# Select matrices of the first layer made by ScalarE as Relu(1 - |column - row|) instead of VectorE's comparisons

## The chip, the cores and the metric

The kernel runs on one core of one Trainium2 chip. The metric is the device time of that core in microseconds (us), from launch to end; lower is better. Two layers of a graph network are computed in one launch, in float32.

## What is computed

There are 4096 nodes with 128 features each and a 4096 x 4096 matrix of zeros and ones that is nearly empty (some 8000 ones). The first layer is graph attention with four heads, the second a graph convolution; each is added to its input and normalised by row.

```python
Wh = (H @ W.T).reshape(n, HEADS, D_K)
e = score_l[:, :, None] + score_r.T[None, :, :]
e = where(e >= 0, e, 0.2 * e);  e = where(A + I > 0, e, -inf)
out = einsum('nhm,mhd->nhd', softmax(e, axis=2), Wh)      # first layer, then elu
x = layernorm(x + elu(out))
A2 = A + 2 I;  dis = rsqrt(sum(A2, axis=1))
x = layernorm(x + relu((A2 * dis[:, None] * dis[None, :]) @ x @ W1.T + b))
```

## The kernel before

The matrix is cut into 8 panels of 512 rows (four tiles of 128). Panels come over DMA in 8 loads of 1 MB each (L351, queue of SyncE) into a ring of 8 buffers, so a panel's load k can start when the same part of the panel before has been packed. TensorE packs each load into 16-bit words (L401), ScalarE copies a panel's words out of PSUM (`words`, L626), and VectorE finds the places of the ones in them (`find`, from L811, MAX8). The ones of a panel become a list of up to 9 x 128 edges, sorted by row; 9 is the number of chunks. For each chunk of edges the kernel keeps the row each edge belongs to (`edge_data[..., ROW]`), the features of its other end, gathered from DRAM by GpSimd (L364), and a select matrix: `select[edge, column]` is 1 where the column is the edge's row. TensorE sums the weighted, gathered rows into their rows by multiplying them with the select matrices (`add_up`, L484).

Work is staged in turns of one panel, q = 0 to 9, and every engine has its order written out by hand. In turn q:

- VectorE runs `find(q)`, `place(q)` (L888), `attend(q - 2)` (L1002 to L1016), `index(q)` (L898 to L923), and then, interleaved step by step, `moment(q - 2)` (L1026 to L1049), `scores(q - 1)`, `weigh(q - 1)` (L939 to L984) and four of the nine comparisons of `selects(q)` (all at L334, in the helper `choose`). The other five stand between the steps of `find(q + 1)`, or of `attend` in turn 8. Each `yield` is a place at which the interleaving moves to the next part; `settle()` makes VectorE wait for its own marked instructions.
- ScalarE runs `distances(q)` (L641, four Abs), the copy of the edge data (L689), `elu_exp(q - 2)` (L653), `root_var(q - 2)` (L658, L660), the copy of the starts (L697), `count_words(q)` (L632), `root_degree(q)` (L646, L648), the Exp of the scores (L702), `words(q + 1)` (L626), and last `scale_out(q - 2)` and `hide(q - 2)` (L668, L678).
- TensorE mixes the eight packs of panel q + 1 with the small products of panel q and ends with `add_up(q - 1)`. In turn 8 it waits for `judge()` of VectorE (L1058 to L1066), runs 14 products that only keep its clock up (L492) and then turns the scores.

The chunks 0, 7 and 8 serve one tile of rows (128 columns), the other six serve two (256 columns), 1920 columns in all; the buffer has 9 x 256 = 2304.

When the eighth panel's normalised rows are stored, GpSimd gathers the edges' rows again for the second layer (72 indirect DMAs, L375), each panel is summed on TensorE with select matrices of its own (made by VectorE at the same L334 from `all_row`), and the results are stored.

Of the kernel before, what the change touches and what calls it, by code (L numbers as in the profile page):

```python
# [5 lines left out]
ALU = mybir.AluOpType  # L6
ACT = mybir.ActivationFunctionType
# [136 lines left out]

def some(part, steps):

    for _ in range(steps):
        yield next(part, None)


def some_now(part, steps):

    for _ in range(steps):
        next(part, None)


def sparse_path(nc, flag, table_rows, scaled_rows, consts, line, x_rows, x_cols, adj_cols, w0, w0_t, a_l, a_r, w1_t,
# [4 lines left out]
    with ExitStack() as ctx:  # L162
# [16 lines left out]
        ones_w = sb("ones_w", [P, P], BF16)  # L179
        eps = sb("eps", [P, 3])  # L180
        w0_sb = sb("w0_sb", [D, D])
# [61 lines left out]

        select = sb("select", [P, 2, CHUNKS, SPAN * P])
        best = sb("best", [P, CHUNKS + 2, HEADS])
        so_far = sb("so_far", [SEGS, LONG])
# [18 lines left out]
        agg_cols = sb("agg_cols", [P, ROWS])  # L265
        result = sb("result", [P, 2, TILES, D])
        bad = sb("bad", [P, 3 * BLOCKS + 2 * PANELS])
# [36 lines left out]
        vec_score, vec_weight = sem("vec_score"), sem("vec_weight")  # L304
        select_ready = sem("select_ready")
        best_ready, best_turned, scanned, seg_back = (sem("best_ready"), sem("best_turned"), sem("scanned"),
# [74 lines left out]
        def _(pe):  # L381
# [93 lines left out]
            def add_up(q):  # L475

                half = q % 2
                pe.wait_ge(select_ready, CHUNKS * (q + 1))
                wait(pe, att_ready, q)
                for j in range(TILES):  # L480

                    pe.wait_ge(weighted, CHUNKS // BATCH * q + (WINDOW[j][1] - 1) // BATCH + 1)
                    for c in range(*WINDOW[j]):
                        ins = nc.tensor.matmul(att_out[:, j // 2, j % 2, :], lhsT=select_cols(half, c, j),  # L484
                                               rhs=gathered[:, half, c, :],
                                               start=(c == WINDOW[j][0]), stop=(c == WINDOW[j][1] - 1))
                ins.then_inc(att_summed, 1)
# [29 lines left out]

            pe.wait_ge(set_up, 6)
            pe.wait_ge(code_ready, 1)
# [71 lines left out]
        def _(act):  # L591
# [26 lines left out]
            act.wait_ge(line_saved, 4)  # L618
            act.wait_ge(set_up, 6)

# [41 lines left out]
            def scale_out(q):  # L662
# [4 lines left out]
                for j in range(TILES):  # L667
# [5 lines left out]
                              scaled[:, half, :, :].rearrange("p j d -> p (j d)")).then_inc(scaled_stored[half], 16)  # L673

            def hide(q):

                for j in range(TILES):
                    nc.scalar.activation(hidden[:, TILES * q + j, :], att[:, q % 2, j, :], ACT.Identity,  # L678
                                         scale=rstd[:, j:j + 1], bias=off_mean[:, j:j + 1]).then_inc(hidden_ready, 1)

            words(0)
            for q in range(PANELS + 2):
# [7 lines left out]
                if q >= 2:  # L690
                    elu_exp(q - 2)
                    root_var(q - 2)
                if q < PANELS:
# [6 lines left out]
                if 1 <= q <= PANELS:  # L700
                    act.wait_ge(score_ready, q)
                    nc.scalar.activation(prob[:], score[:], ACT.Exp).then_inc(score_exp, 1)  # L702
                if q + 1 < PANELS:
                    words(q + 1)
# [40 lines left out]
        def _(dve):  # L745
# [8 lines left out]
            nc.vector.memset(eps[:, 1:2], 2.0).then_inc(set_up, 1)  # L754
            nc.vector.memset(eps[:, 2:3], 0.5 - UNIT).then_inc(set_up, 1)
            mark, settle = running(dve, vec_setup)
            mark(nc.vector.memset(ones_low[:], 1.0))
# [134 lines left out]
            def index(q):  # L892
# [29 lines left out]
                                                    op0=ALU.add, op1=ALU.not_equal),  # L922
                     nc.vector.tensor_copy(all_row[:, q, :], data[:, :, ROW]))  # L923
                yield
                settle()

            def selects(q):
                for c in range(CHUNKS):
                    choose(nc.vector, select[:, q % 2, c, :], c, edge_data[:, q % 2, c, ROW:ROW + 1], select_ready)
                    yield  # L930

# [135 lines left out]

            chosen = iter(())
            for q in range(PANELS + 2):

                normed = moment(q - 2) if q >= 2 else iter(())
                scored = in_turn(scores(q - 1), weigh(q - 1)) if 1 <= q <= PANELS else iter(())
                if q < PANELS:
                    alternate(find(q), chosen)
                    place(q)
                    if q >= 2:
                        alternate(attend(q - 2))
                    alternate(index(q))
                    chosen = selects(q)
                    alternate(normed, scored, later(5, some(chosen, 4)))  # L1080
                else:
                    alternate(attend(q - 2), chosen)
                    if q == PANELS:
                        judge()
                    alternate(normed, scored)
# [467 lines left out]
```

## Time and profile before

| | us |
|---|---|
| median of 3 runs | 367.19 |
| lowest, highest | 365.66, 367.28 |
| profiled execution, its time | 370.15 |
| profiled execution, its span | 368.1 |

| engine | busy us | share of the span |
|---|---|---|
| VectorE (DVE) | 217.9 | 59% |
| TensorE (PE), matmul | 213.1 | 58% |
| TensorE, weight loads (PEld) | 174.0 | 47% |
| GpSimd (POOL) | 140.5 | 38% |
| ScalarE (ACT) | 121.8 | 33% |

The busy time is a sum over stages that differ: the loads of the matrix fill the DMA engines in the first half and stop before 200 us, while the second half has the gathers. So the shares say little of what sets the end, and the rows below are taken stage by stage. "L334" is line 334 of the kernel; "s_" stands before the program's names, and `s_ring` also holds the second layer's gathered rows and select matrices.

### The profile page before, as it was taken

Reading aid. Unit: us, or ns where it says so; the run is one execution under the profiler, and the core shown is the slowest. Engines: PE = TensorE matmul, PEld = TensorE weight load, DVE = VectorE, ACT = ScalarE, POOL = GpSimd, SP = SyncE. Lnnn points to the kernel's source line nnn. Section 1 sums busy time; section 2 is a strip of 40 time slices with the busy share of each in tenths; the row PEclk is TensorE's granted clock in tenths of the full one; section 3 lists DMA queues with packets and bytes.
Section 4 is the critical chain, followed back from the end, with each engine's and each line's share of the span. In section 5 each row is a group of like instructions: output and inputs, shape, how many; then the busy total and the mean of one; then the engine's idle time right before and its main releaser. Section 6 shows DMA issues by size and latency. Waiting matters only on the chain.

```text
span 368.1 us, 6452 instructions
## 1 busy us (share of the span) xinstructions
PE 213.1 (58%) x2248; PEld 174.0 (47%) x2248; DVE 217.9 (59%) x1094; ACT 121.8 (33%) x301; POOL 140.5 (38%) x148
## 2 busy tenths in 40 slices
PE   6681243357676667756677345733576959676530
PEld 2671141246575556746666244332255737445320
DVE  0220844759999999899999976557032664541230
ACT  3140231321273532634525360226023423332220
POOL 0000036073270633606235071003777777777400
PEclk9995555557556585575656756895697898999955
DMA  6999999999999999999993021000123232323201
GB/s 209 430 402 421 421 424 402 422 409 380 410 406 412 398 394 409 396 409 419 407 391 92 2 76 23 1 28 35 50 50 87 79 80 53 85 78 85 65 0 35
DMA packets 21768, 86.25 MB, mean 234 GB/s; under 512 B 4066, under 2 KB 8675, under 8 KB 13539
## 3 DMA queue, kind: packets, MB, share of 16 engines
q1 hardware_dynamic: 9938, 69.44, 46.2%
q0 software_dynamic: 4608, 9.74, 9.7%
q10 hardware_dynamic: 7186, 6.62, 5.2%
q8 instruction: 19, 0.31, 0.4%
q14 instruction: 17, 0.14, 0.1%
HBM read 79.36 MB, written 6.42 MB: 233 GB/s over the span
## 4 chain that ended last, share of the span: by engine, by line
DMA 41%; DVE 19%; POOL 19%; issue 8%; PE 6%; ACT 4%; SPq 1%; POOLq 0%; DVEq 0%; ACTq 0%
DMA s_ring<-adj_cols 39%; POOL s_ring L375 19%; PE s_ps_att L484 3%; DVE s_select L334 2%; PE s_ps_words L492 1%; DVE s_top L811 1%; DMA s_ring<-scaled_rows,s_all_idx 1%; ACT s_sign L632 1%; DVE s_att L1016 1%; DVE s_spread L888 1%; DVE s_gathered L984 1%; DVE s_att L1008 1%; DVE s_stats L1035 1%; DVE s_att L1013 1%; DVE s_att_exp L1026 1%
## 5 line engine op out<-in xcount | busy, mean ns | idle before, releaser
L364 POOL DMA_INDIRECT s_gathered<-table_rows,s_all_idx x72 | 69.8, 970 | 152.2 <-DVE s_all_idx L918 132.7
L375 POOL DMA_INDIRECT s_ring<-scaled_rows,s_all_idx x72 | 70.5, 979 | 53.0 <-DMA scaled_rows<-s_scaled 31.3
L484 PE MATMUL s_ps_att<-s_gathered,s_select 128*128 128x136 f32 x240 | 46.3, 377 | 6.4 <-DVE s_gathered L984 6.3
L401 PE MATMUL s_ps_words<-s_pack_w,s_ring 128*128 128x8 bf16 x1024 | 35.2, 168 | 23.5 <-DMA s_ring<-adj_cols 23.4
L484 PEld LDWEIGHTS s_ps_att<-s_gathered,s_select 128*128 128x128 f32 x240 | 44.9, 282 | 7.1 <-DVE s_select L334 5.5
L401 PEld LDWEIGHTS s_ps_words<-s_pack_w,s_ring 128*128 128x128 bf16 x1024 | 31.8, 103 | 30.1 <-DMA s_ring<-adj_cols 26.4
L584 PE MATMUL s_ps_att<-s_ring 128*128 128x256 f32 (+1 forms) x144 | 32.2, 374 | 23.4 <-DMA s_ring<-scaled_rows,s_all_idx 23.4
L1104 DVE SCALAR_TENSOR_TENSOR s_att<-s_ps_seg,s_dis,s_bias_sb 128x128 f32<-128x128 f32 x32 | 9.0, 343 | 57.3 <-PE s_ps_seg L563 57.3
L584 PEld LDWEIGHTS s_ps_att<-s_ring 128*128 128x128 f32 x144 | 25.6, 204 | 32.4 <-DMA s_ring<-scaled_rows,s_all_idx 29.6
L641 ACT ACTIVATE s_distance<-s_cst,s_off_middle 128x512 f16<-128x512 f32 (+1 forms) x32 | 19.6, 683 | 43.3 <-DVE s_off_middle L859 43.3
L429 PE MATMUL s_ps_edge<-s_row_data,s_spread 128*128 128x26 bf16 x120 | 10.6, 183 | 32.4 <-DVE s_spread L888 32.4
L811 DVE MAX8 s_top<-s_words_sb 128x8 f32<-128x128 f32 x64 | 13.7, 276 | 21.9 <-ACT s_words_sb L626 21.9
L429 PEld LDWEIGHTS s_ps_edge<-s_row_data,s_spread 128*128 128x128 bf16 x120 | 9.8, 104 | 33.1 <-DVE s_spread L888 33.1
L492 PE MATMUL s_ps_words<-s_row_data,s_ones_w 128*128 128x512 bf16 x82 | 24.2, 450 | 0.0
L334 DVE TENSOR_SCALAR s_select<-s_cst,s_edge_data 128x256 f32<-128x256 f32 (+1 forms) x72 | 23.6, 333 | 0.0
L334 DVE TENSOR_SCALAR s_ring<-s_cst,s_all_row 128x256 f32<-128x256 f32 (+1 forms) x72 | 18.7, 338 | 0.0
L740 ACT ACTIVATE s_agg_cols<-s_ps_att 128x512 f32<-128x512 f32 x8 | 4.8, 597 | 39.5 <-PE s_ps_att L584 39.5
L574 PE MATMUL s_ps_att<-s_two_ident,s_scaled 128*128 128x128 f32 x64 | 10.9, 325 | 12.0 <-ACT s_scaled L719 12.0
L626 ACT ACTIVATE s_words_sb<-s_ps_words 128x512 f32<-128x512 f32 x16 | 8.7, 593 | 26.8 <-PE s_ps_words L401 26.8
L574 PEld LDWEIGHTS s_ps_att<-s_two_ident,s_scaled 128*128 128x128 f32 x64 | 10.1, 240 | 12.3 <-ACT s_scaled L719 12.3
L563 PE MATMUL s_ps_seg<-s_w_sb,s_agg_cols 128*128 128x128 f32 x64 | 12.0, 345 | 5.5 <-ACT s_agg_cols L740 5.5
L658 ACT ACTIVATE s_log_var<-s_moments,s_eps 128x4 f32<-128x4 f32 x8 | 2.4, 297 | 36.5 <-DVE s_moments L1040 36.5
(168 smaller groups left out, 448.6 us busy)
## 6 DMA issues: line engine op xcount, KB each, us to landing
s_ring<-adj_cols SPq DMA_DIRECT2D x64, 1024.0 KB, 8.7
table_rows<-s_table ACTq DMA_DIRECT2D x4, 544.0 KB, 17.5
s_x_t<-x_cols SPq DMA_DIRECT2D x4, 512.0 KB, 8.2
scaled_rows<-s_scaled ACTq DMA_DIRECT2D x8, 256.0 KB, 5.3
out<-s_result ACTq DMA_DIRECT2D x8, 256.0 KB, 2.4
s_gathered<-table_rows,s_all_idx POOLq DMA_INDIRECT x72
s_ring<-scaled_rows,s_all_idx POOLq DMA_INDIRECT x72, 2.5
s_cst<-consts SPq DMA_DIRECT2D x1, 212.5 KB, 2.7
```

What stands on the lines that cost most here:

```text
L334: eng.tensor_scalar(out_cols[:, 0:hi - lo], cst[:, C_ROWS + lo:C_ROWS + hi], row, None, ALU.is_equal)\
L364: pool.indirect_dma_start(out=gathered[:, half, c, :], out_offset=None, in_=table_rows, in_offset=bass.IndirectOffsetOnAxis(ap=all_idx[:, ...
L375: pool.indirect_dma_start(out=rows2[:, q, c, :], out_offset=None, in_=scaled_rows, in_offset=bass.IndirectOffsetOnAxis(ap=all_idx[:, q, c: ...
L401: ins = nc.tensor.matmul(ps_words[:, j, w:w + BWORDS], lhsT=values[:, b, j * P:(j + 1) * P, 1], rhs=pack_w[:], start=False, stop=True, ski ...
L429: nc.tensor.matmul(edge_out[:, c, :], lhsT=rows, rhs=row_data[:, t, 0:TAKEN], start=(j == TILES_OF[c][0]), stop=True, skip_group_check=True)
L484: ins = nc.tensor.matmul(att_out[:, j // 2, j % 2, :], lhsT=select_cols(half, c, j), rhs=gathered[:, half, c, :], start=(c == WINDOW[j][0] ...
L492: nc.tensor.matmul(ps_words[:, 0:2, :].rearrange("p j w -> p (j w)"), lhsT=ones_w[:], rhs=row_data[:].rearrange("p t s -> p (t s)")[:, 0:B ...
L563: ins = nc.tensor.matmul(lin_out[:, j * D:(j + 1) * D], lhsT=agg_cols[:, j * P:(j + 1) * P], rhs=w1_sb[:], start=True, stop=True)
L574: nc.tensor.matmul(out_cols[:, j * P:(j + 1) * P], lhsT=scaled[:, half, j, :], rhs=two_ident[:], start=(j == 0), stop=True, skip_group_che ...
L584: ins = nc.tensor.matmul(out_cols[:, cols], lhsT=rows2[:, q, c, :], rhs=select2[:, q % SELECTS, c, 0:len(TILES_OF[c]) * P], start=False, s ...
L641: nc.scalar.activation(distance[:, j, 0:(hi - lo) * P], cst[:, C_EDGES + lo * P:C_EDGES + hi * P], ACT.Abs, bias=off_middle[:, j:j + 1]).t ...
L811: nc.vector.max(top[:, 0, j, 8 * s:8 * s + 8], words_sb[:, j, s * WORDS // 2:(s + 1) * WORDS // 2]).then_inc(words_read, 1)
```

## The change

The nine comparisons of a panel's first-layer select matrices leave VectorE. In their place VectorE writes minus the edges' rows (one small instruction in `index`), and ScalarE makes the matrices in two steps: nine Abs of (column - row) into a float16 buffer (`off_rows(q)`, which stands between `elu_exp(q - 2)` and `root_var(q - 2)`), and one Relu(1 - that) over all 2304 columns (`selects(q)`, which stands between the Exp of the scores and `words(q + 1)`). Columns and rows are whole numbers, so this is 1 where they agree and 0 elsewhere. The semaphore `select_ready` now counts panels and not chunks. The buffer of the second layer's results lies in the memory of the first layer's gathered rows, which makes room for the float16 buffer. A constant 1 and a zeroed float16 buffer are set up at the start. The second layer's select matrices stay on VectorE.

```diff
-        eps = sb("eps", [P, 3])
+        eps = sb("eps", [P, 4])
+        off_row = sb("off_row", [P, CHUNKS, SPAN * P], F16)
+        minus_row = sb("minus_row", [P, 2, CHUNKS])
-        result = sb("result", [P, 2, TILES, D])
+        result = gathered[:].rearrange("p k c d -> p (k c d)")[:, 0:2 * ROWS].rearrange("p (k j d) -> p k j d", k=2, j=TILES)
...
-                pe.wait_ge(select_ready, CHUNKS * (q + 1))
+                pe.wait_ge(select_ready, q + 1)
...
+            def off_rows(q):
+
+                act.wait_ge(minus_ready, q + 1)
+                for c in range(CHUNKS):
+                    lo, hi = TILES_OF[c][0] * P, (TILES_OF[c][-1] + 1) * P
+                    nc.scalar.activation(off_row[:, c, 0:hi - lo], cst[:, C_ROWS + lo:C_ROWS + hi], ACT.Abs,
+                                         bias=minus_row[:, q % 2, c:c + 1]).then_inc(off_row_ready, 1)
+
+            def selects(q):
+
+                act.wait_ge(off_row_ready, CHUNKS * q + CHUNKS)
+                wait(act, att_summed, q - 1)
+                nc.scalar.activation(select[:, q % 2, :, :], off_row[:], ACT.Relu, scale=-1.0, bias=eps[:, 3:4])\
+                    .then_inc(select_ready, 1)
...
                 if q >= 2:
                     elu_exp(q - 2)
+                if q < PANELS:
+                    off_rows(q)
+                if q >= 2:
                     root_var(q - 2)
...
                 if 1 <= q <= PANELS:
                     act.wait_ge(score_ready, q)
                     nc.scalar.activation(prob[:], score[:], ACT.Exp).then_inc(score_exp, 1)
+                if q < PANELS:
+                    selects(q)
                 if q + 1 < PANELS:
                     words(q + 1)
...
+            nc.vector.memset(eps[:, 3:4], 1.0).then_inc(set_up, 1)
+            nc.vector.memset(off_row[:], 0.0).then_inc(set_up, 1)
...
                      nc.vector.tensor_copy(all_row[:, q, :], data[:, :, ROW]))
+                nc.vector.tensor_scalar(minus_row[:, q % 2, :], data[:, :, ROW], -1.0, None, ALU.mult)\
+                    .then_inc(minus_ready, 1)
...
-            def selects(q):
-                for c in range(CHUNKS):
-                    choose(nc.vector, select[:, q % 2, c, :], c, edge_data[:, q % 2, c, ROW:ROW + 1], select_ready)
-                    yield
...
-                    alternate(find(q), chosen)
+                    alternate(find(q))
...
-                    chosen = selects(q)
-                    alternate(normed, scored, later(5, some(chosen, 4)))
+                    alternate(normed, scored)
                 else:
-                    alternate(attend(q - 2), chosen)
+                    alternate(attend(q - 2))
```

## Rows read from the trace of the kernel before

**Rows 1.** Page, part 2: mean busy share of the DMA engines, 40 slices of 9.2 us

```profile
DMA  6999999999999999999993021000123232323201
```

**Rows 2.** Page, part 4: the chain that ended last, share by engine

```profile
DMA 41%; DVE 19%; POOL 19%; issue 8%; PE 6%; ACT 4%; SPq 1%; POOLq 0%; DVEq 0%; ACTq 0%
```

**Rows 3.** VectorE by time: start us, us, instruction; the first MAX8 of find(4) to find(7)

```profile
128.36 0.86 DVE L811 MAX8 s_top<-s_words_sb 128x8 f32<-128x128 f32 x4
...
151.40 0.87 DVE L811 MAX8 s_top<-s_words_sb 128x8 f32<-128x128 f32 x4 [0.46 <-ACT s_words_sb L626]
...
173.83 0.86 DVE L811 MAX8 s_top<-s_words_sb 128x8 f32<-128x128 f32 x4
...
196.36 0.86 DVE L811 MAX8 s_top<-s_words_sb 128x8 f32<-128x128 f32 x4
```

**Rows 4.** Chain of waits by time (start us, us, what): the second layer's gathers begin

```profile
253.91 2.82 POOL s_ring L375
```

**Rows 5.** VectorE by time, turn 6: selects inside find, then index, moments and weights

```profile
174.61 0.33 DVE L334 TENSOR_SCALAR s_select<-s_cst,s_edge_data 128x256 f32<-128x256 f32 x1
174.86 0.86 DVE L811 MAX8 s_top<-s_words_sb 128x8 f32<-128x128 f32 x4
...
176.32 0.17 DVE L823 CAST s_whole<-s_top 128x64 int32<-128x64 f32 x1
176.41 0.34 DVE L334 TENSOR_SCALAR s_select<-s_cst,s_edge_data 128x256 f32<-128x256 f32 x1
176.68 0.21 DVE L829 TENSOR_TENSOR s_top<-s_top,s_power 128x64 f32<-128x64 f32 x1
...
188.36 0.16 DVE L923 COPY s_all_row<-s_edge_data 128x9 f32<-128x9 f32 x1
...
191.41 0.34 DVE L1040 BATCH_NORM_AGGREGATE s_moments<-s_stats 128x2 f32<-128x6 f32 x4
...
194.25 0.23 DVE L977 TENSOR_TENSOR s_gathered<-s_prob,s_counts 128x72 f32<-128x72 f32 x1 [0.32 <-ACT s_prob L702]
```

**Rows 6.** ScalarE by form: xcount, busy us, mean ns, idle before us

```profile
L632 ACT ACTIVATE s_sign<-s_words_sb,s_eps 128x1024 bf16<-128x1024 f32 x8 | 9.1, 1137 | 0.0
...
L719 ACT ACTIVATE s_scaled<-s_hidden,s_dis 128x128 f32<-128x128 f32 x32 | 10.0, 389 | 0.1
...
L599 ACT ACT_TABLE_LOAD x1 | 1.3, 1283 | 3.6 <-issue 3.6
```

**Rows 7.** ScalarE by time: words of panel 5, then turn 6's Abs, Ln, Exp and words

```profile
150.66 1.09 ACT L626 ACTIVATE s_words_sb<-s_ps_words 128x512 f32<-128x512 f32 x2 [1.92 <-PE s_ps_words L401]
...
181.50 2.45 ACT L641 ACTIVATE s_distance<-s_cst,s_off_middle 128x384 f16<-128x384 f32 x4 [4.00 <-DVE s_off_middle L859]
...
191.79 0.30 ACT L658 ACTIVATE s_log_var<-s_moments,s_eps 128x4 f32<-128x4 f32 x1 [4.30 <-DVE s_moments L1040]
...
193.98 0.25 ACT L702 ACTIVATE s_prob<-s_score 128x72 f32<-128x72 f32 x1
195.48 1.08 ACT L626 ACTIVATE s_words_sb<-s_ps_words 128x512 f32<-128x512 f32 x2 [1.25 <-PE s_ps_words L401]
```

**Rows 8.** TensorE by time: last pack of the matrix, add_up(6), add_up(7)

```profile
194.85 0.59 PE L401 MATMUL s_ps_words<-s_pack_w,s_ring 128*128 128x8 bf16 x16 [1.51 <-DMA s_ring<-adj_cols]
...
217.87 6.34 PE L484 MATMUL s_ps_att<-s_gathered,s_select 128*128 128x136 f32 x30 [2.55 <-DVE s_gathered L984]
...
238.43 3.71 PE L484 MATMUL s_ps_att<-s_gathered,s_select 128*128 128x136 f32 x30 [1.05 <-DVE s_gathered L984]
```

**Rows 9.** VectorE by time, turn 8: end of attend(6), selects, judge, first scan

```profile
226.51 0.68 DVE L1016 TENSOR_TENSOR s_att<-s_att,s_quotient 128x512 f32<-128x512 f32 x1
227.11 0.47 DVE L334 TENSOR_SCALAR s_select<-s_cst,s_edge_data 128x128 f32<-128x128 f32 x2
227.50 0.17 DVE L1058 TENSOR_SCALAR s_bad<-s_degree 128x32 f32<-128x32 f32 x1
...
234.81 0.48 DVE L951 TENSOR_TENSOR_SCAN s_so_far<-s_starts_t,s_ps_seg 36x159 f32<-36x159 f32 x1 [3.84 <-PE s_ps_seg L447]
```

More of the change, by code:

```diff
@@ L142, in in_turn @@
         yield from part
[L145 to L154, printed above, removed]
 def sparse_path(nc, flag, table_rows, scaled_rows, consts, line, x_rows, x_cols, adj_cols, w0, w0_t, a_l, a_r, w1_t,
@@ L304, in sparse_path @@
         vec_score, vec_weight = sem("vec_score"), sem("vec_weight")
-        select_ready = sem("select_ready")
+        select_ready, minus_ready, off_row_ready = sem("select_ready"), sem("minus_ready"), sem("off_row_ready")
         best_ready, best_turned, scanned, seg_back = (sem("best_ready"), sem("best_turned"), sem("scanned"),
@@ L516, in _ @@
                 ins.then_inc(proj_done, 1)
-            pe.wait_ge(set_up, 6)
+            pe.wait_ge(set_up, 8)
             pe.wait_ge(code_ready, 1)
@@ L618, in _ @@
             act.wait_ge(line_saved, 4)
-            act.wait_ge(set_up, 6)
+            act.wait_ge(set_up, 8)
             def words(q):
@@ L1066, in judge @@
                 nc.vector.tensor_reduce(bad_row[:], bad[:], AX_X, ALU.add).then_inc(bad_ready, 1)
-            chosen = iter(())
             for q in range(PANELS + 2):
```

## The prediction, made before the changed kernel was run

> **What bounds the kernel now.** I read the slices of the page first, then the chain of work that ended last, then the three engines' instructions by time. The slices show the DMA engines full up to about 193 us and nearly idle behind [rows 1]. The chain is put at 41% on DMA, 19% on VectorE and 19% on GpSimd [rows 2]. By time that is three stages. The loads of the matrix set the pace up to find(5). From there VectorE's own order sets it until the eighth panel's rows are stored. From 253.91 us the 72 gathers of the second layer run one behind the other to the end, with only the last panel's sums behind them [rows 4]; the change touches nothing there, so whatever moves that start moves the end by as much.
>
> So the question is when turns 5 to 9 are done. find(5), find(6), find(7) start at 151.40, 173.83, 196.36: turns of 22.43 and 22.53 us [rows 3]. Only find(5) had VectorE idle before it (0.46 us, for the words of its panel), and those words waited 1.92 us for TensorE, which waited for the last load [rows 3, 7]. In turns 5 and 6 the words were ready a little before VectorE got to them: for panel 7 the copies start at 195.48, and the copies of panel 5 needed 0.74 us from their start (150.66) to the first MAX8 (151.40), so VectorE could have started at 196.22 and did at 196.36 [rows 3, 7]. That is the first thing to hold: from find(6) on, VectorE and the loads run level within about 0.15 us to 0.4 us, and a faster VectorE alone can't bring find(7) forward by more, because the last load is packed only at 194.85 + 0.59 [rows 8].
>
> **What leaves VectorE.** Nine comparisons a panel. What one costs is not its length but how far it pushes the next instruction. The first in find pushes MAX8 from 174.61 to 174.86: 0.25 us. The third stands between L823 and L829, which waits for L823 anyway: L823 ends at 176.49, L829 could start some 0.03 later at 176.52 and starts at 176.68: 0.16 us [rows 5]. The second stands before such a wait too (0.15), and the last two are half as wide; two such take 0.39 us where VectorE runs on (227.11 to 227.50), 0.06 less each than the wide one, so 0.08 each [rows 9]. Sum in find: 0.25 + 0.15 + 0.16 + 0.16 = 0.72 us. Of the four behind the scores, those ahead of L977 cost nothing, since L977 waits 0.32 us for ScalarE's Exp [rows 5]; the other two cost some 0.15 and 0.26.
>
> **What comes to VectorE.** One instruction on 9 columns, like L923 (0.16 us). It isn't among those that the next settle waits for, and L923 has to end before L1026 starts, so I cost it at nothing, at most 0.1 us. Two memsets at the start, one of 2304 columns. No such width is in the trace; at the rate of the comparison (256 columns in 0.25 us) it is 2.3 us, and VectorE waits about 10 us for the weights right behind it. Without that cover it would cost these 2.3 us.
>
> **What comes to ScalarE.** First nine Abs over 1920 columns in all. The four Abs of `distances` have the same 1920 columns and take 2.45 us [rows 7]. An activation costs 0.389 us at 128 columns and 1.137 at 1024 [rows 6], hence 0.835 ns a column and 0.28 us fixed; the four of 2.45 us then overlap by 0.094 at each seam. Five more instructions add 5 x 0.19: 3.4 us. Without any overlap it would be 3.85. Second, one Relu over 2304 columns: 0.28 + 2304 x 0.835 = 2.2 us. Nothing in the trace is that wide; the nearest is the 1024 columns of L632, from which the rate is. ScalarE gets 5.5 us a turn, for 2.2 us that leave VectorE.
>
> The Trainium skill ("ScalarE: Activation LUTs", Rules for kernel authors) speaks against this trade: relu and other simple arithmetic belong on VectorE, which is faster per element. The rows agree on the engine time (5.5 against 2.2 us), and counted as engine time the change would lose 3.3 us a turn; the sum here goes by what waits on each engine instead.
>
> **Where it lies.** I put the start of a find at 0 and use turn 6 (173.83). Before: L923 at 14.53, moments done at 17.92 (191.41 + 0.34), Ln at 17.96, the Exp of the scores at 20.15 (193.98) [rows 5, 7]. After: L923 at 13.81, minus_row done at 14.05, the Abs from 14.08 to 17.45, Ln from 17.36 (the moments are there at 17.2, so ScalarE is late by 0.15). Ln to the Exp is ScalarE's own sequence of 2.19 us: Exp at 19.55. Queued behind the Abs on ScalarE are Ln, rstd, the starts, the sign count and the Exp; VectorE waits for the last. It still comes 0.6 us earlier than now.
>
> Behind the Exp stands the Relu: from 19.71 to 21.92. And behind that the words of the next panel, which is the wait that takes the place of VectorE's work: copies from 21.83, first MAX8 0.74 later: 22.57. Before it was 22.53. VectorE itself is done at about 21.6 and idles nearly 1 us. So **the turn stays as long as it was**: the chain find, index, Abs, Ln to Exp, Relu, words, find closes at 22.57. After two such turns find(5) would be free to start about 0.3 us before its words come (151.40); find(6) at 173.97, find(7) at 196.53, 0.17 late.
>
> What is behind the words, `scale_out` and `hide`, ends some 4.1 us into the next turn, and the next Abs of `distances` starts at about 7 (181.50 - 173.83 = 7.67 less 0.7) [rows 7], so they stay hidden.
>
> Turn 7 has no words to copy, so nobody waits for its Relu. There the full gain arrives: the Exp comes 0.6 us earlier, and 0.13 more because no comparison stands between L977 and L984. add_up(6) waited 2.55 us for L984 [rows 8], so it starts 0.73 earlier counted from find(7). **Turn 8** has the other five comparisons between the steps of attend(6), and judge behind them. Three wide ones each save 0.14 to 0.16 and the last two 0.39 (227.11 to 227.50, L1016 needn't be waited for) [rows 9]: 0.82 us. TensorE's 14 warming products start only when judge is done, and VectorE waits 3.84 us for the product that follows them [rows 9]; that is the path, so the 0.82 counts in full. Turn 9 is unchanged.
>
> **Sum:** +0.17 - 0.73 - 0.82 = -1.4 us, all before the gathers, which keep their length. The profiled execution would go from 370.15 to 368.8. The median of the runs shown, 367.19, is 3 us below the profiled one; the same difference gives **365.8 us** (-0.38%). A measurement of this kernel tells about 0.5% (1.84 us) from no change.
>
> **Rivals.**
>
> *A, forecast:* the turns keep their length, turns 7 and 8 give 1.4 us. Chance 0.52; 364.9 to 366.8 us.
>
> *B, ScalarE's chain is longer than I have it.* For it: the chain closes at 22.57 with no slack, and a turn holds nine Abs, each with its own pointer and semaphore, of which I took 0.09 of overlap from a row of only four. Against it: the widths and forms are known. If a turn grows by e, turns 2 to 4 lose 3e less the 0.3 of waiting at find(5), turns 5 to 7 lose e each: 6e - 0.3 against the 1.4. It turns to a loss from e = 0.28. With no overlap at all among the Abs (3.85 for 3.4) e is 0.45: +2.4 - 1.4 = +1.0, 368.2 us. For over 0.5% slower e has to reach 0.6, 370 us at e = 0.7. Chance 0.23, of which 0.09 beyond 369.
>
> *C, the turns shrink after all, or TensorE is quicker on the stretch that is left.* If Abs and Relu run at the bare rate, find(7) starts at the loads' limit, 196.2, 0.3 before the forecast: 365.4. And the same 30 products take 6.34 us in add_up(6) and 3.71 in add_up(7), behind the warming products [rows 8]; I take that for the granted clock, and shifted idle times could change what add_up(6) gets: up to 2.6 us less, 363.2. Chance 0.22; the middle is 364.7.
>
> *D, Relu needs another table.* Then each turn holds two loads of 1.28 us [rows 6], e = 2.6, and 6e - 0.3 - 1.4 is 13.9: 381 us. Against it: one load serves Abs, Sign, Ln, Exp, Identity and Copy in this kernel [rows 6]. Chance 0.03. The Trainium skill (same page, Table sets: the hidden batching unit) says that cheap functions, relu and abs among them, are in every set; no row here shows a Relu.
>
> **How the numbers follow.** The forecast is A's 365.8. The range takes A whole, B up to e = 0.5 and C down to 363.6, 0.4 short of its limit: 363.6 to 368.6. Faster than 365.35: C and a quarter of A, 0.22 + 0.13 = 0.35. Slower than 369.03: B's end and D, 0.09 + 0.03 = 0.12. Between: 0.53.
>
> **What would show it.** In turns 3 to 6 of the changed kernel VectorE should wait some 0.8 to 1 us before its first MAX8 for the words, and ScalarE should go from the Exp through the Relu (2.2 us) into the words without idling; the turns should measure 22.5 to 22.6. The nine Abs should take 3.4 us. add_up(6) should follow find(7) by 20.8 us (now 21.51), and the warming products should follow attend(6) 0.8 us sooner. The first gather of the second layer should start near 252.5. I am wrong if a turn is longer than 22.9, if the Relu isn't hidden in turn 7, or if the gathers take another length.

## The result, and the profile after

| | before | after |
|---|---|---|
| median, 5 executions each, us | 367.19 | 362.47 |
| lowest, highest, us | 365.66, 367.77 | 360.37, 367.44 |
| profiled execution, its time and span, us | 370.15, 368.1 | 367.44, 365.4 |

The ratio is 0.9862, 95% interval 0.9826 to 0.9898; the ratios here and below count an execution over 1.5% above the fastest of its kernel as slow and leave it out (1 of these 5, 6 of 12 in after_again), so they flatter a kernel whose own times spread, while the medians, means and ranges take in every execution. The forecast was 365.8 in a range of 363.6 to 368.6: the time came out 4.7 us below the old one, not 1.4. But the changed kernel's times spread more than its median tells. In 23 executions of it (these 5, 12 in after_again, 6 in after_third) they lie from 360.1 to 370.1 (median 363.4, mean 364.7); 103 of the kernel before, taken beside all the runs below, lie from 362.7 to 370.9 (median and mean 366.3). The difference of the means is 1.65 us, with a 95% interval of some 0.1 to 3.2. Taken set by set it is 3.9, 0.3 and 2.2 us.

The page of the changed kernel, part 1 (busy us, share of the span, instructions): VectorE loses 12.1 us, ScalarE gains 42.7.

```profile
PE 212.9 (58%) x2243; PEld 175.5 (48%) x2248; DVE 205.8 (56%) x1032; ACT 164.5 (45%) x381; POOL 140.4 (38%) x148
```

Its groups by form on ScalarE (xcount, busy us, mean ns, idle before): two of the three that are new (the third is 24 Abs of 128 columns), and one table load as before.

```profile
L670 ACT ACTIVATE s_off_row<-s_cst,s_minus_row 128x256 f16<-128x256 f32 x48 | 19.9, 493 | 0.0
L677 ACT ACTIVATE s_select<-s_off_row,s_eps 128x2304 f32<-128x2304 f16 x8 | 17.6, 2201 | 0.0
...
L589 ACT ACT_TABLE_LOAD x1 | 1.3, 1283 | 3.6 <-issue 3.6
```

ScalarE by time in turn 2 (start us, us, instruction): nine Abs, Ln, Exp, Relu and words without a gap. It answers [rows 7].

```profile
94.82 3.38 ACT L670 ACTIVATE s_off_row<-s_cst,s_minus_row 128x128 f16<-128x128 f32 x9 [1.15 <-DVE s_minus_row L936]
98.11 0.28 ACT L648 ACTIVATE s_log_var<-s_moments,s_eps 128x4 f32<-128x4 f32 x1
...
100.28 0.25 ACT L710 ACTIVATE s_prob<-s_score 128x72 f32<-128x72 f32 x1
100.43 2.20 ACT L677 ACTIVATE s_select<-s_off_row,s_eps 128x2304 f32<-128x2304 f16 x1
102.53 1.06 ACT L616 ACTIVATE s_words_sb<-s_ps_words 128x512 f32<-128x512 f32 x2
```

VectorE by time, the starts of find(2), find(3), find(6), find(7), answering [rows 3]. VectorE now waits before each for the words (`words_sb`), and the turn from find(2) to find(3) is 22.52 us. The 2.27 us before find(6) are a load's: the words were copied late because the last pack of their panel waited 2.69 us for its load.

```profile
80.73 1.64 DVE L823 MAX8 s_top<-s_words_sb 128x8 f32<-128x128 f32 x8 [1.18 <-ACT s_words_sb L616]
103.25 1.71 DVE L823 MAX8 s_top<-s_words_sb 128x8 f32<-128x128 f32 x8 [0.93 <-ACT s_words_sb L616]
...
172.62 1.65 DVE L823 MAX8 s_top<-s_words_sb 128x8 f32<-128x128 f32 x8 [2.27 <-ACT s_words_sb L616]
195.31 1.65 DVE L823 MAX8 s_top<-s_words_sb 128x8 f32<-128x128 f32 x8 [1.16 <-ACT s_words_sb L616]
```

TensorE by time in turns 7 and 8, answering [rows 8]: add_up(6), 13 of the 14 warming products (one record is missing), add_up(7). Then GpSimd, the first gather of the second layer, 253.91 before [rows 4].

```profile
216.09 5.52 PE L474 MATMUL s_ps_att<-s_gathered,s_select 128*128 128x136 f32 x30 [2.55 <-DVE s_gathered L993]
...
225.54 4.66 PE L482 MATMUL s_ps_words<-s_row_data,s_ones_w 128*128 128x512 bf16 x13 [0.16 <-issue]
...
234.34 6.61 PE L474 MATMUL s_ps_att<-s_gathered,s_select 128*128 128x136 f32 x30 [1.06 <-DVE s_gathered L993]
```

```profile
252.72 2.81 POOL L365 DMA_INDIRECT s_ring<-scaled_rows,s_all_idx  x1 [31.75 <-DMA scaled_rows<-s_scaled]
```

add_up(6) follows find(7) by 20.78 us where it was 21.51 [rows 3, 8], as forecast. But add_up(7) takes 6.61 us for 3.71 before, and the profile still comes out 2.7 us shorter: other things moved that the sum doesn't have. Against the kernel before, the product behind judge comes 3.39 us earlier (1.05 from find(7), 0.73 and 0.79 from the two terms, 0.82 from a shorter add_up(6)). From there to add_up(7) it is 0.70 us less, add_up(7) costs 2.90 more, and so the first gather comes 1.19 us earlier. The remaining 1.5 us lie behind the first gather, where the forecast had "the gathers, which keep their length": from there to the end it was 114.2 us and is now 112.7. In the 20 profiles taken, of both kinds of kernel, this stretch lasts from 110.6 to 114.2 us, 112.3 on average for either kind, and the profile that the forecast started from has the longest.

### The profile page after: what moved, and what is told of

It reads as the page before. It is cut to its first block, busy times and chain, and to the rows that moved or that the text cites. A ratio compares the mean times of both kernels' runs of the same rounds, so it can differ in the third digit from the quotient of the medians.

```text
span 365.4 us, 6471 instructions
## 1 busy us (share of the span) xinstructions
PE 212.9 (58%) x2243; PEld 175.5 (48%) x2248; DVE 205.8 (56%) x1032; ACT 164.5 (45%) x381; POOL 140.4 (38%) x148
## 3 DMA queue, kind: packets, MB, share of 16 engines
q10 hardware_dynamic: 7186, 6.62, 5.3%
## 4 chain that ended last, share of the span: by engine, by line
DMA 54%; POOL 19%; DVE 8%; issue 7%; PE 6%; ACT 3%; SPq 1%; POOLq 0%; DVEq 0%; ACTq 0%
DMA s_ring<-adj_cols 52%; POOL s_ring L365 19%; PE s_ps_att L474 3%; PE s_ps_words L482 1%; DMA s_ring<-scaled_rows,s_all_idx 1%; ACT s_off_row L670 1%; PE s_ps_seg L553 1%; DVE s_att L1025 1%; DMA scaled_rows<-s_scaled 1%; DVE s_att L1017 1%; SPq L333 0%; DVE s_att L1022 0%; ACT s_scaled L658 0%; DVE s_top L823 0%; ACT s_gathered L741 0%
## 5 line engine op out<-in xcount | busy, mean ns | idle before, releaser
L670 ACT ACTIVATE s_off_row<-s_cst,s_minus_row 128x256 f16<-128x256 f32 (+1 forms) x72 | 27.0, 459 | 10.8 <-DVE s_minus_row L936 10.8
L482 PE MATMUL s_ps_words<-s_row_data,s_ones_w 128*128 128x512 bf16 x77 | 21.4, 427 | 0.9 <-issue 0.8
L564 PE MATMUL s_ps_att<-s_two_ident,s_scaled 128*128 128x128 f32 x64 | 11.9, 348 | 12.0 <-ACT s_scaled L729 12.0
L677 ACT ACTIVATE s_select<-s_off_row,s_eps 128x2304 f32<-128x2304 f16 x8 | 17.6, 2201 | 0.0
L564 PEld LDWEIGHTS s_ps_att<-s_two_ident,s_scaled 128*128 128x128 f32 x64 | 11.1, 262 | 12.3 <-ACT s_scaled L729 12.3
L553 PE MATMUL s_ps_seg<-s_w_sb,s_agg_cols 128*128 128x128 f32 x64 | 12.6, 357 | 5.5 <-ACT s_agg_cols L750 5.5
```

What stands on the lines that cost most here:

```text
L482: nc.tensor.matmul(ps_words[:, 0:2, :].rearrange("p j w -> p (j w)"), lhsT=ones_w[:], rhs=row_data[:].rearrange("p t s -> p (t s)")[:, 0:B ...
L564: nc.tensor.matmul(out_cols[:, j * P:(j + 1) * P], lhsT=scaled[:, half, j, :], rhs=two_ident[:], start=(j == 0), stop=True, skip_group_che ...
L670: nc.scalar.activation(off_row[:, c, 0:hi - lo], cst[:, C_ROWS + lo:C_ROWS + hi], ACT.Abs, bias=minus_row[:, q % 2, c:c + 1]).then_inc(off ...
L677: nc.scalar.activation(select[:, q % 2, :, :], off_row[:], ACT.Relu, scale=-1.0, bias=eps[:, 3:4])\
```

## The experiments

The theory after the first comparison: the change is worth its two VectorE terms, about 1.5 us, and everything over that is where the steps of TensorE's granted clock fall in turns 7 and 8. The clock has two levels in these traces, 1.00 (2.4 GHz) and 0.50 (1.2 GHz); a value between them is the mean of a stretch with a step in it. Rows that are quoted of TensorE give busy us of a run of like products as their second number. Rivals: the pace of the loads; the memory of the result buffer; a gain of the change that holds at any clock.

### The two kernels again

No edit.

> The kernel before, unchanged, for a second profile and for the spread. Theory 1 (the extra gain is the pace of the loads, which VectorE's five-panel-long backlog hid before): find(7) starts within 1 us of 196.4 again even where the last load lands earlier. Theory 2 (the extra gain is the granted clock in turns 7 and 8, which differs from run to run): add_up(6) and add_up(7) take 6.3 or 3.7 us in other combinations than before, and the span follows. Time 367 us, ratio 1.00.

> The changed kernel, unchanged, for a second profile. Turns of 22.5 to 22.7 us wherever the words don't wait for a load; Abs 3.4 us, Relu 2.2 us. Theory 1: find(7) starts 0.5 to 2 us before 196.4 with the last load. Theory 2: find(7) at 196.5 and the difference lies in add_up(6), add_up(7) or the warming products. Time 362.5 us, ratio 0.987.

Measured, 12 executions each: before 366.47 (363.96 to 370.84), ratio 1.002; after 366.34 (360.12 to 370.10), ratio 0.991 [0.987, 0.995]. The medians of all twelve are 0.1 us apart. In the profiled execution of before (366.75) add_up(6), the 13 recorded products and add_up(7) take 6.36, 5.15 and 3.71 us; in that of the changed kernel (369.83) 6.73, 5.73 and 6.62. The profiles have find(7) at 195.60 (before) and 194.75 (after): before's own repeat starts it 0.76 us earlier than the first profile did [rows 3]. Over all profiles taken, find(7) starts at 195.5 on average in the seven of kernels whose select matrices come from VectorE (195.1 to 196.4) and at 195.4 in five of the changed kernel (194.8 to 196.4). So the 1.05 us by which find(7) came earlier in the first comparison (196.36 to 195.31) is the scatter of the loads, not the change, and theory 1 of these two expectations (a gain by the loads' pace) falls.

> The changed kernel unchanged, for a profile of its shorter group of times and for the two groups on another chip. Theory 1: in a short execution add_up(7) takes 3.7 us and the products run at the higher clock for more of their length, so the first gather of the second layer starts 3 to 6 us before that of a long execution, while find(7) and the step from find(7) to add_up(6) (20.8 us) are the same in both. Rival: the groups differ in the loads, find(7) by 3 us or more.

Measured, 6 executions: 363.41 (360.63 to 368.61), ratio 0.989 [0.983, 0.994]. The profile was meant to catch a short execution and caught the longest of the six, with add_up(6) at 6.37 us, the 13 recorded products at 5.54 (granted clock 0.50 over 227 to 232 us) and add_up(7) at 3.71 (1.00); the first gather starts at 252.94. So a long execution needs no long add_up(7): this one has find(7) late (196.36) and 113.56 us behind the first gather, about 1 us over the average each.

### The memory alone

```diff
-        result = sb("result", [P, 2, TILES, D])
+        result = gathered[:].rearrange("p k c d -> p (k c d)")[:, 0:2 * ROWS]...
```

> The kernel before with one part of the change alone: the second layer's results lie in the memory of the gathered rows; the comparisons stay on VectorE. Theory that the memory does nothing: 367 us, ratio 1.00 within 0.3%. Rival (addresses change how fast the transfers or the engines run): up to 3 us shorter, 364 us, the part of the gain that the select matrices don't explain.

Measured, 12 executions: 365.61 (364.92 to 367.48), ratio 1.0006 [0.998, 1.003]. It doesn't move the time. Its times lie within 2.6 us, where the kernel before on the same chip has 7.5 us in 29 executions; no run here says why.

### The Relu behind the words

```diff
-                if q < PANELS:
-                    selects(q)
                 if q + 1 < PANELS:
                     words(q + 1)
+                if q < PANELS:
+                    selects(q)
```

> The changed kernel with the Relu behind the copies of the next panel's words instead of ahead of them. If the wait for the Relu sets the turn (22.57 us) wherever the loads don't, turns shrink to VectorE's own 21.7 us or to the loads; with the loads' limit of 194.6 for the last words find(7) gains 0.1 to 0.5 us, 362.2 us. If the loads are already the only limit: no difference, ratio to the changed kernel 1.000. If a faster VectorE also lets the loads come sooner: 1 to 3 us shorter.

Measured: 362.26 (360.22 to 369.15), ratio 0.988 [0.984, 0.992]. The turn from find(2) to find(3) shrinks to 21.58 us, VectorE's own length (it waits for no words there), and find(7) comes at 194.44, the earliest of all profiles but by only 0.1 us; one profile doesn't tell that from the scatter of the loads. The spread hides a few tenths; late_warm below asks again.

### Without the warming products

Both kernels without the 14 and the 4 products of turn 8:

```diff
-                    pe.wait_ge(words_copied, 2 * PANELS)
-                    keep_warm(14)
...
-                if q == PANELS:
-                    keep_warm(4)
```

> The kernel before without the 14 and the 4 warming products of turn 8, so that add_up(6) and add_up(7) both run at the lower granted clock in every run (6.3 and 6.6 us). VectorE's wait of 3.84 us for the product behind them goes, add_up(7) takes 2.9 us more: some 1 to 3 us shorter than before, 363 to 365 us, with little spread. It is the partner of after_cold.

> The changed kernel without the same 18 products. Theory 1 (what the prediction summed is all that the change gives by itself, and the rest comes from the clock of turns 7 and 8): 1.4 to 2 us shorter than before_cold, and no second group of times. Theory 2 (the change gives more than the sum, whatever the clock): 3.5 to 5 us shorter than before_cold.

Measured: before_cold 366.06 (364.25 to 368.53), ratio 1.000; after_cold 363.29 (361.23 to 365.80), ratio 0.992 [0.988, 0.995]. Without the products nothing is gained and nothing lost for the kernel before, where 1 to 3 us were expected; the two differ by 2.8 us in their medians, between the two theories. TensorE by time, before_cold and then after_cold: add_up(6), the product behind judge, add_up(7).

```profile
216.94 5.99 PE L484 MATMUL s_ps_att<-s_gathered,s_select 128*128 128x136 f32 x30 [2.55 <-DVE s_gathered L980]
...
227.32 0.19 PE L540 MATMUL s_ps_first<-s_cst,s_bad_row 128*1 128x1 f32 x2 [3.94 <-DVE s_bad_row L1062]
...
233.56 6.21 PE L484 MATMUL s_ps_att<-s_gathered,s_select 128*128 128x136 f32 x30 [2.03 <-DVE s_gathered L980]
```

```profile
216.19 5.37 PE L474 MATMUL s_ps_att<-s_gathered,s_select 128*128 128x136 f32 x30 [2.55 <-DVE s_gathered L989]
...
225.14 0.19 PE L530 MATMUL s_ps_first<-s_cst,s_bad_row 128*1 128x1 f32 x2 [3.14 <-DVE s_bad_row L1071]
...
231.23 6.36 PE L474 MATMUL s_ps_att<-s_gathered,s_select 128*128 128x136 f32 x30 [2.03 <-DVE s_gathered L989]
```

The first gathers begin at 251.54 and 249.38, 2.16 us apart: 0.75 at the start of add_up(6) (find(7) is 0.1 apart), 0.62 in its length, 0.81 from its end to the product behind judge (4.39 and 3.58), and nothing net behind. 0.62 of the 2.16 is clock: even without the products the clock rises within add_up(6) (0.70 over 221 to 222 us in before_cold, 0.71 over 219 to 220 in after_cold), so this pair isn't free of it, and the expectation of two add_ups at the lower clock throughout was wrong.

### No select matrices at all

The changed kernel without the nine Abs and the Relu. It leaves the select matrices at zero, so its sums are not those of the reference.

> The changed kernel without the nine Abs and the Relu: the select matrices are zeros throughout, so the first layer's sums are left out and the sparse path's results are not those of the reference. What ScalarE's added work costs. By the sum: ScalarE's queue behind index is 5.5 us shorter, VectorE's turn 21.7 us, so the loads alone set turns 2 to 6; find(7) at the loads' limit, 0.3 to 1 us earlier than with them; in turn 7 nothing (the Exp at most 0.15 us earlier). 0.5 to 1 us shorter than the changed kernel at the same clock. If the Relu ahead of the words cost more than that, 2 us or more.

Measured: 362.89 (361.25 to 369.52), ratio 0.989 [0.984, 0.995]; find(7) at 195.20. The turn from find(2) to find(3) is 21.49 us where the changed kernel has 22.52, so ScalarE's work does lengthen a turn that no load holds up; by find(7) nothing of it is left, and in six times that spread over 8 us a cost under 1 us can't be seen.

### Products in the idle times

The products ahead of the wait for judge, alone (warm_ahead), and in the gaps of turns 7 and 8 (the others; the pair before_warm and after_warm has fewer of them, and late_warm is after_warm with the Relu behind the words). The edit of the fullest form:

```diff
                     pack(q + 1, 1)
+                    if q == PANELS - 1:
+                        pe.wait_ge(words_copied, 2 * PANELS)
+                        keep_warm(8)
                     hand_out(q)
...
                 if q == PANELS:
+                    keep_warm(14)
                     pe.wait_ge(bad_ready, 1)
...
-                    pe.wait_ge(words_copied, 2 * PANELS)
-                    keep_warm(14)
...
                     turn_best(q - 1)
+                    if q >= PANELS - 1:
+                        keep_warm(4 if q < PANELS else 8)
...
-                if q == PANELS:
-                    keep_warm(4)
+                if q >= PANELS - 1:
+                    keep_warm(6)
```

> The changed kernel with 8 warming products ahead of the wait for judge in place of 14 behind it: they run while TensorE has nothing to do (about 4 us), and the score product follows judge at once. If the clock reached there holds to add_up(7): 3 to 4 us shorter than the changed kernel's shorter times, 357 us. If the clock falls again before add_up(7): VectorE's wait of 3.2 us gone, add_up(7) at 6.6 us: about 361 to 364 us.

Measured: 361.12 (360.09 to 363.34), ratio 0.986 [0.981, 0.991]. Over six executions the spread is 3.2 us without the products that stood on the path. The clock fell again, to 0.50 from 228 to 234 us, and add_up(7) took 4.61 us: the second of the two expectations.

> The kernel before with the warming products moved into TensorE's idle times of turns 7 and 8 (8 ahead of hand_out(7), 4 and 6 around turn_back(6), 8 ahead of the wait for judge, 4 and 4 around turn_back(7)) in place of 14 behind judge. Both add_ups should run at 3.7 us, VectorE's wait behind judge is gone: 2.6 + 3 us shorter than before, 360.5 us. Partner of after_warm.

> The changed kernel with the same placing. Theory 1 (the change by itself gives 0.73 in turn 7 and 0.82 in turn 8, and what lies over that is where the clock's steps fall): 1.4 to 2.2 us shorter than before_warm, about 358.5 us, and one group of times only. Theory 2 (it gives more at any clock): 3.5 us or more shorter than before_warm.

> after_warm with the Relu behind the copies of the next panel's words. If the Relu ahead of the words costs anything by the loads' pace: up to 0.5 us shorter than after_warm; if the loads are the limit of find(7) anyway: the same time.

Measured, 6 executions each: before_warm 361.63 (360.21 to 363.23), ratio 0.988; after_warm 359.26 (358.45 to 362.30), ratio 0.981; late_warm 360.96 (358.07 to 362.37), ratio 0.985. The pair differs by 2.4 us in its medians, a little more than theory 1 allows. In both profiles of the pair the clock fell again before add_up(7) (4.62 and 5.67 us), so it isn't free of the clock either. The Relu behind the words isn't shorter than ahead of them.

> before_warm with more products in the gaps of turn 8 (14 ahead of the wait for judge, 8 behind turn_best(7), 6 behind turn_back(7)), so that TensorE is hardly idle from turn 7 to add_up(7). Both add_ups at 3.7 us: 1 us shorter than before_warm, 360.5 us. If the clock falls in spite of the products, add_up(7) takes 5 us or more and they only cost: 361 to 363 us. Partner of after_full.

> The changed kernel with the same products. Theory 1: 1.5 to 2.2 us shorter than before_full, 358.5 us, add_up(7) in 3.7 us. Theory 2 (the change gives more at any clock): 3.5 us or more.

Measured: before_full 360.39 (358.22 to 361.11), ratio 0.985 [0.980, 0.990]; after_full 359.28 (358.05 to 359.78), ratio 0.982 [0.978, 0.987], the shortest kernel here. In both profiles the granted clock is 1.00 from the start of add_up(6) to the end of add_up(7), so this pair shows the select matrices alone. before_full, then after_full; the last row of each is the clock over that stretch (busy us of PE, PEld, DVE, ACT and POOL, then the granted clock, the DMA share, GB/s):

```profile
217.05 3.71 PE L484 MATMUL s_ps_att<-s_gathered,s_select 128*128 128x136 f32 x30
...
225.14 0.19 PE L544 MATMUL s_ps_first<-s_cst,s_bad_row 128*1 128x1 f32 x2 [0.92 <-DVE s_bad_row L1070]
...
231.15 3.71 PE L484 MATMUL s_ps_att<-s_gathered,s_select 128*128 128x136 f32 x30 [0.63 <-DVE s_gathered L988]
...
217.00:235.00 18.00, 15.38 (x105) 11.17 (x106) 11.56 (x48) 6.69 (x18) 4.76 (x4) 1.00 0.18 50
```

```profile
216.19 3.71 PE L474 MATMUL s_ps_att<-s_gathered,s_select 128*128 128x136 f32 x30 [0.72 <-DVE s_gathered L997]
...
223.48 0.19 PE L534 MATMUL s_ps_first<-s_cst,s_bad_row 128*1 128x1 f32 x2
...
229.34 3.71 PE L474 MATMUL s_ps_att<-s_gathered,s_select 128*128 128x136 f32 x30 [0.63 <-DVE s_gathered L997]
...
216.00:234.00 18.00, 16.08 (x108) 11.61 (x111) 11.21 (x45) 9.06 (x21) 3.94 (x4) 1.00 0.17 49
```

add_up(6) 0.86 us earlier (find(7) 0.21 of it), judge's product 1.66, add_up(7) 1.81, the first gather 1.79 (246.62 and 244.83). The medians differ by 1.1 us, the means too (95% interval some 0 to 2.2), the spans by 1.7: the medians lie under theory 1's 1.5 to 2.2 and the profiles in it, and there is no room for theory 2's 3.5.

### The turn-8 term alone, and put back

```diff
-                    alternate(normed, scored, later(5, some(chosen, 4)))
+                    alternate(normed, scored, later(5, some(chosen, 4) if q < PANELS - 1 else chosen))
```

> The kernel before with all nine comparisons of panel 7 in turn 7, where VectorE waits 5.3 us for add_up(6) anyway, and none in turn 8. Theory 1: the step from the end of add_up(6) to the product behind judge shrinks from 4.4 to 3.6 us (0.8 us), which is more than half of what the whole change gives by itself: 365.3 us where the kernel before has 366.1. Rival (turn 8 isn't bound by VectorE there): no difference.

Measured: 363.75, ratio 0.993 [0.989, 0.997]. The step from the end of add_up(6) (216.74 + 6.61) to the product behind judge (226.93) is 3.58 us. In the kernel before it is 4.37: from 217.87 + 6.34 [rows 8] to 228.58, where its trace has that product. The difference is 0.79 us; that term stands by itself. And the twelve times now lie in three places: six from 361.4 to 362.4, three near 365.3, three from 369.5 to 370.1. Of the kernel before none of 103 is under 362.5 and five are at 369.5 or over; of the changed kernel nine and four of 23. A kernel that differs from the one before by 0.8 us of VectorE's time has the changed kernel's spread, and in its long profiled execution add_up(7) takes 6.57 us.

```diff
-                    alternate(normed, scored)
+                    chosen = again(q) if q == PANELS - 1 else iter(())
+                    alternate(normed, scored, later(5, some(chosen, 4)))
                 else:
-                    alternate(attend(q - 2))
+                    alternate(attend(q - 2), chosen)
```

`again(q)` holds the nine comparisons, with nobody to read what they write.

> The changed kernel with nine comparisons on VectorE besides, written to memory that nobody reads any more (columns of x that were used): four in turn 7 and five in turn 8, at the old places. Theory 1: 0.15 us later at add_up(6) and 0.8 us later at judge, so 1 us longer at the same clock, with the moments of turn 8 nearer to those of the kernel before: add_up(7) mostly at 3.7 us as there, the times in one group at 363 to 366 us. Rival: two groups as in the changed kernel, each 1 us later.

Measured: 365.32 (362.81 to 369.24), ratio 0.999 [0.995, 1.004]. The step from the end of add_up(6) to the product behind judge is 4.38 us again. The comparisons put back take the whole gain away and with it the times of 360 to 362.5. Neither expectation holds cleanly: the lower edge moves by 2.7 us and not by 1, and the spread stays, at 6.4 us.

### A short and a long execution of the changed kernel

No edit.

> The changed kernel unchanged, one look. If this execution is a short one (360 to 363 us): add_up(7) 3.7 us, the products behind judge 4.7 us or less, add_up(6) 5.7 us or less, find(7) within 1 us of 195.5. If it is a long one (366 us or more): add_up(7) at 6.6 us or the products at 5.5 us or more.

> Once more the changed kernel unchanged, with the expectations of after_fourth: a short execution has add_up(7) at 3.7 us and short products, a long one has one of the two at the lower clock.

Measured on one chip: 360.96 and 369.62, a short and a long one with the lengths expected, but for add_up(6) in the short one (5.89 us, not 5.7 or less). after_fourth, TensorE by time, and under it the stretch of 224 to 232 us (busy us of each engine, then the granted clock, the DMA share, GB/s):

```profile
215.82 5.89 PE L474 MATMUL s_ps_att<-s_gathered,s_select 128*128 128x136 f32 x30 [2.55 <-DVE s_gathered L993]
...
225.64 2.97 PE L482 MATMUL s_ps_words<-s_row_data,s_ones_w 128*128 128x512 bf16 x13 [0.16 <-issue]
...
232.75 3.71 PE L474 MATMUL s_ps_att<-s_gathered,s_select 128*128 128x136 f32 x30 [1.06 <-DVE s_gathered L993]
```

```profile
224.00:232.00 8.00, 5.00 (x27) 2.41 (x28) 5.81 (x31) 1.65 (x5) 0.00 (x0) 1.00 0.01 2
```

after_fifth, the same:

```profile
216.58 6.72 PE L474 MATMUL s_ps_att<-s_gathered,s_select 128*128 128x136 f32 x30 [2.54 <-DVE s_gathered L993]
...
227.41 5.73 PE L482 MATMUL s_ps_words<-s_row_data,s_ones_w 128*128 128x512 bf16 x13 [0.34 <-issue]
...
237.28 6.61 PE L474 MATMUL s_ps_att<-s_gathered,s_select 128*128 128x136 f32 x30 [1.06 <-DVE s_gathered L993]
```

```profile
224.00:232.00 8.00, 4.78 (x13) 1.88 (x15) 5.13 (x21) 0.63 (x1) 0.00 (x0) 0.63 0.01 2
```

The first gather starts at 248.26 and 255.68, 7.42 us apart. Of that find(7) has 0.66, add_up(6) 0.83, the products 2.76 and add_up(7) 2.90, together 7.15. The last three of these are the clock. It is one kernel, so none of it is the change. The executions differ by 8.66 us: the other 1.2 lie behind the first gather (110.64 us to the end in one, 111.82 in the other).

## Why the prediction was wrong

**What held.** The turn: forecast 22.57, measured 22.52 (find(2) to find(3)) and 22.63 the next. The turn before find(6) was 23.96, beyond the 22.9 that was named as a sign of being wrong, but by a late load and not by ScalarE. The Abs took 3.38 us for 3.4; Ln came 17.38 us behind find's start for 17.36, the Exp at 19.55 for 19.55, the Relu took 2.20 for 2.2; VectorE's new wait was 0.93 for 0.8 to 1. The wide memset took 1.02 us for 2.3, under the same cover. The turn-8 term is 0.79 for 0.82 (before_early7). The turn-7 term is 0.73 in the first two profiles (21.51 to 20.78) and 0.66 by the averages (21.49 in the seven profiles with VectorE's comparisons, 20.83 in nine of the changed kernel, with whatever warming products).

Relu needed no table. With the clock held high the whole change measures 1.1 (medians) to 1.8 us (profiles) where the sum was 1.4. Rival B had no part: its e was 0, by the turns of 22.52 and 22.63 us. Its price was mis-added, though: nine Abs with no overlap at all are 9 x 0.28 + 1920 x 0.835, an estimated 4.1 us, and not 3.85, which keeps the overlap of the first four.

Two points where pages were cited can be closed: the rule of the Trainium skill ("ScalarE: Activation LUTs", Rules for kernel authors) that relu belongs on VectorE holds for engine time and decides nothing here; and the cost it gives for an activation with a pointer as bias (same page, What ACT_TABLE_LOAD costs: 280 ns and 0.833 ns an element, by which 2304 columns are an estimated 2199 ns) meets the 2201 ns of the row.

**What was wrong** is the step "that is the path, so the 0.82 counts in full. Turn 9 is unchanged": the work behind judge was moved as a block of fixed length. It isn't one. In traces of the changed kernel, unedited, its 13 recorded products take 2.97, 4.66, 5.54 or 5.73 us and add_up(7) 3.71 or 6.61, by the clock granted at that moment; with add_up(6), at 5.52 to 6.73, that is some 7 us between the ends. Rival C saw the clock but only for add_up(6) and only down to 2.6 us; the products, whose one purpose is the clock, weren't priced at its other level, although the trace of before had granted them 0.50:

```profile
228.00:232.00 4.00, 3.42 (x10) 1.28 (x11) 2.90 (x13) 0.00 (x0) 0.00 (x0) 0.50 0.01 4
```

A shift of 0.8 us (before_early7) is enough to change how the steps fall: times under 362.5 appear, which the kernel before never had, and those of 369.5 and over become more frequent. Four of the result's five executions fell among the shorter ones.

**The second wrong step** is that one time was forecast from one profiled execution and a median of three. The median of before, 367.19, was 0.9 us above the mean of its 103 executions. The changed kernel's median of five lay 2.2 us under the mean of its 23; by twelve executions in another run it was 366.34. So the 4.7 us split into 0.9, 2.2 and 1.65 us of difference in the means. That last figure has an interval of 0.1 to 3.2, so that it is near the 1.4 of the sum shows little; what shows the change's own worth is the pair with the clock held. And the gathers didn't "keep their length": the stretch from the first of them to the end varies by 3.6 us among the 20 profiles, whatever the kernel. Part of that is the clock again: the eight products L563 (L553 in the changed kernel) behind the last sums take 2.07 us in before and 1.16 in after_fourth. Another part is the last store, from whose issue to the end it is 9.0 and 7.6 us.

**What came out by luck:** the first gather, forecast near 252.5 and measured at 252.72. find(7) was 1.05 us early by the loads, add_up(6) and the stretch from judge's product to add_up(7) were 1.5 us quicker, and add_up(7) was 2.9 us slower.

**What stays open:** what decides at each wait whether the clock stays up or falls; no run varied the idle time alone. That the pairs without the products and with some of them differ by 2.8 and 2.4 us, where the one with the clock held differs by 1.1, is put down to the clock by the lengths in one profile each and isn't shown. Why after_nine loses 2.7 us at its lower edge for 1 us of work isn't known.

## What to carry to other kernels

Where dummy products stand on the critical path to raise the clock, price every TensorE group from there on at both levels, and treat any shift upstream of them as a draw between the two. Put such products into idle times and not behind the wait: here that was worth 5.5 us by the ratio and 6.4 by the medians (before_full), against 1.1 to 1.8 for the change, and six executions lay within 1.7 to 2.9 us, where six of the changed kernel (after_third) lay within 8. To measure a change of one microsecond, hold the clock in both kernels first and compare those; without that, time more than five executions and look at all of them before you trust a median.

## What the runs showed of the hardware

- The same 30 float32 products take 3.71 us at a granted clock of 1.00 (2.4 GHz) and 6.61 to 6.73 where all but their last 0.7 us or less ran at 0.50 (1.2 GHz) (after, after_again, after_fifth), the 13 bfloat16 products of 512 columns 2.97 (after_fourth) and 5.73 (after_fifth).
- In after_fourth the granted clock was 1.00 from 221 to 232 us, through the 3.15 us in which TensorE waited for judge (its product at 225.29). In after_fifth it was 0.63 over 222 to 223, 1.00 from 223 to 226, 0.57 over 226 to 227 and 0.50 from there to 232: it rose later and fell at the end of the same wait (3.14 us). The idle time is the same and the outcome is not.
- In before_full, with at most 0.9 us idle at a time between 217 and 235 us, the clock stayed at 1.00; in before_warm, idle for 2.21 us ahead of judge's product and with four products behind it, it was at 0.98 over 224 to 226 and at 0.50 over 226 to 232.
- Nine Abs of 128 and 256 columns overlap like four of 384 and 512: 3.38 us measured (after), 3.4 by the 0.094 us of each seam.
- Behind the first gather of the second layer the same work lasts from 110.64 us (after_fourth) to 114.19 (before).
